# RWKV block with coupled FFN on 8 cores: fewer warm-up turns at the start, and twelve placed behind the own tile's statistics

## The diff under test

The loop of warm-up turns goes from four rounds of eight to three. Behind it come four more turns, which wait until two blocks (the first half) of the own tile have mean and variance, and then eight, which wait until all four have.

```diff
         NET_BANK = 6
         EDGE_BANK = 2
-        WARM_UP = 4
+        WARM_UP = 3
+        LATE_TURNS = (4, 8)
         RESTS = 2
...
             warm_up(WARM_UP)
+            for half, turns in enumerate(LATE_TURNS):
+                pe.wait_ge(s_mv, SUB // 2 * (half + 1))
+                for k in range(turns):
+                    nc.tensor.transpose(ps[:, PAIR_A + k // SUB, k % SUB * P:(k % SUB + 1) * P], ident[:, :], ident[:, :])
 
             def transpose_x(n):
```

## The computation

```python
xn = layernorm(x)                                  # [1, 4096, 256]
xx = shift_by_one_token(xn)
xk, xv, xr = (xn * mix + xx * (1 - mix) for mix in (mix_k, mix_v, mix_r))
k, v, r = xk @ Wk.T, xv @ Wv.T, xr @ Wr.T
s = (sigmoid(r) * wkv(time_decay, time_first, k, v)) @ Wo.T
gf = global_net(xn.mean(tokens))
out = xn
for _ in range(3):
    tf = coupling_net(out)                         # 4 layers, gelu, sigmoid
    out = out + (0.1 + rng * (0.7 * gf + 0.3 * tf - 0.5) * 2) * twist(out)
return x + s * silu(out)
```

## The kernel as it stood

| what | before |
|---|---|
| time, median of 3 runs | 114.13 us (113.61 to 129.94) |
| the profiled execution's own time | 114.23 us |
| its span, slowest core (core 0) | 112.5 us |
| spans of cores 0 to 7 | 112.5, 109.4, 109.6, 111.2, 109.6, 111.0, 109.7, 111.5 us |
| mean granted TensorE clock, cores 0 to 7 | 0.974, 0.993, 0.990, 0.983, 0.986, 0.989, 0.988, 0.986 |
| TensorE busy, core 0 | 100.9 us (90%) |
| VectorE busy, core 0 | 94.3 us (84%) |
| ScalarE busy, core 0 | 71.0 us (63%) |
| chain that ended last: TensorE, ScalarE, VectorE, DMA | 55%, 18%, 15%, 6% |

### One profiled run, no edit

How to read it: one execution, slowest core, us unless ns; L and a number is a source line. 1 busy time by engine, 2 the same in 40 slices (tenths; PEclk the granted TensorE clock), 3 DMA queues, 4 the chain that set the end, 5 groups by cost and what they waited for, 6 DMA issues and landing times.

```text
span 112.5 us, 1232 instructions; the slowest of 8 cores (109.4 to 112.5 us)
## 1 busy us (share of the span) xinstructions
PE 100.9 (90%) x314; PEld 49.9 (44%) x314; DVE 94.3 (84%) x236; ACT 71.0 (63%) x124; POOL 30.6 (27%) x64
## 2 busy tenths in 40 slices
PE   3993999999999997979999999999999999999800
PEld 3983545454464544346444444444343444433200
DVE  0339799997966999999696999999999299999881
ACT  4104928958727679499991189999921599425720
POOL 3202533989988084936100000000000000000000
PEclk9999599999999999999999999999999999999995
DMA  1999999930000000000000000000000005000004
GB/s 23 190 251 313 327 337 337 327 126 0 6 0 6 0 0 0 0 0 0 0 0 3 0 6 0 0 0 0 0 0 0 0 0 182 4 0 0 0 23 163
DMA packets 3190, 7.38 MB, mean 66 GB/s; under 512 B 480, under 2 KB 752, under 8 KB 3184
## 3 DMA queue, kind: packets, MB, share of 16 engines
q1 hardware_dynamic: 3008, 7.28, 20.7%
q10 hardware_dynamic: 176, 0.04, 0.2%
HBM read 6.79 MB, written 0.52 MB: 65 GB/s over the span
## 4 chain that ended last, share of the span: by engine, by line
PE 55%; ACT 18%; DVE 15%; DMA 6%; issue 4%; SPq 0%; ACTq 0%; DVEq 0%
PE ps L1004 12%; PE ps L1029 11%; PE ps L1059 7%; PE ps L978 6%; DMA x_all<-x 6%; PE ps L960 5%; PE ps L1068 5%; DVE mixed L670 4%; DVE x_all L673 4%; PE ps L1036 3%; ACT xn_stage L500 2%; ACT mixed L500 2%; ACT weight L489 2%; ACT xn_stage L503 2%; DVE stats L628 2%
## 5 line engine op out<-in xcount | busy, mean ns | idle before, releaser
L1029 PE MATMUL ps<-x_all,w_kvr 128*128 128x512 f32 x56 | 26.5, 601 | 0.0
L1004 PE MATMUL ps<-mixed,w_kvr 128*128 128x512 f32 x56 | 25.0, 592 | 0.0
L628 DVE BATCH_NORM_STATS2 stats<-x_all 128x6 f32<-128x256 f32 x32 | 11.3, 413 | 6.6 <-DMA x_all<-x 6.6
L1029 PEld LDWEIGHTS ps<-x_all,w_kvr 128*128 128x128 f32 x56 | 10.2, 190 | 11.7 <-issue 11.7
L1004 PEld LDWEIGHTS ps<-mixed,w_kvr 128*128 128x128 f32 x56 | 10.2, 190 | 11.0 <-issue 10.0
L396 POOL TENSOR_SCALAR xn_stage<-x_all,neg_mean,rstd 128x256 f32<-128x256 f32 x24 | 13.6, 582 | 1.0 <-issue 0.8
L452 ACT ACTIVATE prev_v<-ps,one_minus 128x512 f32<-128x512 f32 x14 | 9.6, 688 | 6.5 <-PE ps L960 6.2
L670 DVE SCALAR_TENSOR_TENSOR mixed<-ps,vecs,weight 128x512 f32<-128x512 f32 x14 | 10.5, 747 | 2.6 <-ACT weight L454 2.6
L960 PE MATMUL ps<-ident,xn_stage 128*128 128x128 f32 x64 | 9.3, 283 | 3.6 <-DVE xn_stage L642 2.0
L960 PEld LDWEIGHTS ps<-ident,xn_stage 128*128 128x128 f32 x64 | 7.3, 143 | 8.5 <-issue 4.4
L689 DVE CUSTOM_DVE_ANT_0 weight<-ps,far 128x512 f32<-128x512 f32 x14 | 9.2, 686 | 1.7 <-PE ps L1004 1.7
(11 more groups left out here) (136 smaller groups left out, 144.9 us busy)
## 6 DMA issues: line engine op xcount, KB each, us to landing
x_all<-x SPq DMA_DIRECT2D x7, 512.0 KB, 11.5
x_all<-x SPq DMA_DIRECT2D x2, 256.0 KB, 5.2
x_all<-x_own_t SPq DMA_DIRECT2D x1, 512.0 KB, 3.3
out<-h SPq DMA_DIRECT2D x2, 256.0 KB, 2.1
w_c<-cn_w_p SPq DMA_DIRECT2D x1, 256.0 KB, 7.9
w_kvr<-wk_p SPq DMA_DIRECT2D x1, 256.0 KB, 8.3
w_kvr<-wv_p SPq DMA_DIRECT2D x1, 256.0 KB, 10.0
r_tanh<-distance_in SPq DMA_DIRECT2D x1, 256.0 KB, 10.6
```

The source lines that it names most:

```text
L628: V.bn_stats(stats[:, n, k, :], raw(n, k)).then_inc(s_stat, 1)
L1004: last = mm(ps[:, k_pair(n) + m, :], w_kvr[:, 0, k, columns], mixed[:, ring(n, 0), k, :], start=(k == 0), stop=(k == M - 1))
L1029: last = mm(bank, w_kvr[:, 1, k, columns], mixed_v(n)[:, k, :], start=(k == 0), stop=(k == M - 1))
```

## On the chip

The kernel needs nearly the same time, 0.45% less.

| | before | after |
|---|---|---|
| time, median | 114.47 us (113.37 to 129.94, 23 runs) | 113.68 us (113.24 to 127.33, 23 runs) |
| ratio to before, 95% interval | | 0.9955 [0.9941, 0.9969] |
| profiled execution's own time, and its span | 114.23, 112.5 us | 113.38, 111.6 us |
| spans of cores 0 to 7 | as above | 109.6, 111.6, 110.3, 111.2, 111.4, 110.0, 110.0, 111.5 us |
| mean granted clock, cores 0 to 7 | as above | 0.982, 0.997, 0.986, 0.994, 0.985, 0.996, 0.984, 0.994 |

The kernel is 0.45% faster, 0.5 us, clear of the measurement. By this rule before has 14 of them, with their median at 114.06 us, and after has 18, at 113.61.

A forecast was written before the change was run, and what follows sets the result against it. Bound by one chain, own tile through VectorE to a nearly gapless TensorE, with the late load setting the slowest core. Regaining about 0.7 of 1.3 us lost to the clock gave 113.6 us, range 112.6 to 114.8.

The forecast's parts named there:

- The step that what is gained is the clock's loss: TensorE's start on late cores: the gain comes only where the clock had fallen, 0.7 us there and nothing elsewhere.
- The step that of the 1.3 us lost on TensorE 0.7 reach the end: Turns of x and coupling layer, core 0: of 1.3 us lost to the clock, about 0.7 remain at its end.
- how often, and how much: First coupling layer: 1.2 GHz from 11 us on core 0, costing 0.95 us plus 0.31 in the turns of x.
- the pace of the turns: Identity turns on core 0: 0.20 us each, 24 ending at 6.69, four at 7.50, eight at 10.13 us.
- The counter-case: Core like core 7: early turns end near 6.5 us, idling before the second half costs the clock; 0.7 us lost, 114.8.
- The step that cores whose tile lands early may start up to 0.5 us later and don't matter: Early-tile cores: four extra turns delay the chain by up to 0.5 us, but these cores end 3 us earlier.

## Review

### Why the prediction was right

The main cause, as the runs show it: before the change TensorE sat idle for 1.9 to 2.7 us in one piece on the cores whose own tile landed late, and on some of them the granted clock then fell to 0.50 of full speed, the 1.2 GHz level, just as the tile's chain went through TensorE. A mean granted clock below 0.98 marks such a core: 36 of 144 had one before the change (in a set of 18 executions), and in 17 of the 18 such a core was the slowest. The twelve late turns fill or split that stretch, and the clock no longer falls: 0 of 144 cores after. The slowest core's span went from 112.6 to 111.8 us (medians of 18 executions each), and the time from 114.47 to 113.68 us, ratio 0.9955 [0.9941, 0.9969].

- **Time and range.** I gave 113.6 us within 112.6 to 114.8 and no change beyond 2%; 113.68 was measured. That it is so close is partly luck. The gain of 0.7 us, taken off the median of 114.13 known then, gives 113.4 and not 113.6, and the kernel before itself had medians of 114.06 to 114.40 us in three sets of compared executions.
- **The step that what is gained is the clock's loss.** Shown. With the waits but no turns behind them the kernel kept the falls (19 of 64 cores) and was not faster, ratio 1.0045 [1.0003, 1.0087]; with the same 36 turns all at once it kept them too (17 of 96 cores), 0.9990 [0.9962, 1.0017]; with the late turns and the old four rounds it had none (0 of 48), and its compared executions took 113.75 to 114.12 us. So it is the place of the turns that pays, not the waits by themselves, not the number of turns alone, and not the round that was removed.
- **The step that of the 1.3 us lost on TensorE 0.7 reach the end.** Right in size: the slowest core's median span fell by 0.8 us (112.6 less 111.8), and the median of the compared executions by 0.45 (114.06 less 113.61), against other executions of before. The reason was not in the prediction. From 10.7 to 23.5 us the chain of a late core that keeps its clock goes over ScalarE and VectorE, before the change (core 7) as after it (core 1), and the slowed TensorE has to overtake that first.
- **A step that missed: how often, and how much.** The prediction took the fall for something that one of the late cores of some executions has, and one size of it. In 18 of 18 compared executions of before at least one core was below 0.98, and in 15 of 16 of another set. And there is a long fall besides: all 14 executions of before between 115.4 and 116.1 us, of 45 under 120, have a slowest core with a mean clock of 0.963 or 0.964 and a span of 113.7 to 114.3 us, about 2 us above 111.8. The ratio so understates what the change does: beside the runs of the change itself, 4 of before's 18 executions under 120 us took 115.24 to 115.92 us and are not compared. With them the mean goes from 114.39 to 113.60 us, 0.8 less; after the change none of 18 is above 113.94.
- **A step that was mis-sized: the pace of the turns.** I let all 36 run at 0.20 us each and had the first 24 end at 6.69, the four at 7.50 and the eight at 10.13 us. On a late core (core 1) they ended at 6.24, 6.68 and 9.35: the last four took 0.60 and the eight 1.09 us, the full pace, since the engine had sped up by then. The idle pieces were 1.58 and 0.71 us there, not 1.0 and 0.2, and on the other late cores of that execution 1.13 and 0.70, 0.21 and 0.70, and a single one of 0.71; the clock held on all four.
- **The counter-case** (early turns that end sooner, so that the idle time ahead of the second half costs the clock, 114.8 us) happened on no core of 144, though its premise came true on core 1: 1.58 us idle from 6.68 us on. It was not far off: with the four middle turns left out, a core that waited 1.99 us for the second half lost its clock between 9 and 10 us, and so did another that waited 1.08 us, between 10 and 11; the ratio was 1.0008 [0.9965, 1.0051]. With the four turns and without the eight it was 1.0066 [1.0021, 1.0111]. Neither group gives the gain alone. Whether all twelve turns behind the second half would give it was not tested.
- **The step that cores whose tile lands early may start up to 0.5 us later and don't matter.** They don't matter: they end at 109.6 to 110.3 us in the profiled execution, well below 111.6.

On which idle stretches cost the clock: before the change 2.04 us did on one core, while 2.48 us did not on another of the same execution; with all 36 turns at once 2.58 us did where 2.39 did not; and with the eight late turns but not the four, pieces of 1.08 and 0.64 us did, where 1.52 and 0.64 did not. The Trainium skill, TensorE: Matmul & The Clock Gate, section "Part 1: The HAM clock gate (the "warmup" mystery)", says that the gate looks at activity in windows that run freely and do not restart with the kernel. By that rule the same idle stretch falls differently across them from core to core and execution to execution, which agrees with the falls that begin near 8, 9, 10, 11 and 12 us here; that this is what decides was argued, not isolated by a run.

### What to carry to other kernels

Where every execution lands a few tenths of a microsecond apart, compare the cores: a slowest core with a lower mean granted clock points to TensorE's idle time, and the granted clock microsecond by microsecond says when it fell, at times over a microsecond after that idle time ended (idle until 9.85 us, the fall between 11 and 12, with all 36 turns at once). Dummy turns at the start did not protect the tile here, even with four more of them. Put some behind the semaphores of the load or the statistics that the engine really waits for, so that no long idle piece is left, and few enough that they don't delay the real work (the eight turns took 1.09 us of the 1.8 between their release and the tile). Then count the fallen cores over many executions, as no length of an idle piece was a safe bound here. Test each group by itself: here each of the two alone was worth nothing or worse.

### What was not expected of the hardware

- Falls come in two lengths. The short ones lasted about 3 us (core 0 of the kernel before: 0.50 from 11 to 14, 0.80 in the next microsecond) and left a mean clock near 0.975; the long ones not quite 7 us (with the waits and no late turns: from the window 10 to 11 us, at 0.69, to the window 17 to 18, at 0.90) and left 0.963. TensorE was busy through almost all of both.
- The clock can fall while the engine is busy: with 36 turns at once it fell in the window 11 to 12 us, after a whole microsecond of work in the window before.
- The granted clock reads 1.00 during the first turns, which run slowly: their weight loads take 230 ns at the start and 140 ns later, at 1.00 both times. The mean granted clock thus doesn't count the slow start, and of the start only the durations of the turns tell.
